# Local attention: alternating score products, stacked edge products, and a mask laid by ScalarE

## What was changed

1. The scores of a tile are one stage: for each pair of heads and each window, the product of the even head (partitions 0 to 63, into S[0]) is followed by that of the odd head (partitions 64 to 127, into S[1]). Before, all even heads came first, and the odd heads in a second block later in the step.
2. ScalarE copies the mask into the two banks (`lay_mask`) after VectorE has read the scores of the tile before, in place of TensorE's product with the identity. One product with the identity per bank stays, ahead of the loop.
3. The edge products take four heads at once: `pE` and `vE` stack the probabilities and values of four heads in the 128 partitions, with `pE` block-diagonal, so that 4 products (K = 128) replace 16 (K = 32). SyncE issues 7 transfers for `pT`, 4 for `pE` and 4 for `vE` where it issued 8 in all.
4. All engines' orders are new, and some lags: the edge products go from lag 5 to 4, `exps` from 5 to 4, `copy_weighed` from 6 to 5, `sum_exp` from 4 to 3, `turn` 0 to 2 from 2 to 3. TensorE's wait values for the scores are computed ahead of them (`ready`).

```diff
 
                     if v == 0:
-                        sp.wait_ge(pT_zero, 1)
+                        sp.wait_ge(pT_zero, 2)
                     sp.wait_ge(pd_set, 2 * (v + 1))
                     if v >= 1:
                         sp.wait_ge(weighed, 4 * v)
                     for w in range(QW):
                         for before in range(2):
-                            q = (w - before) % QW
-                            dst = pE[q * WIN:(q + 1) * WIN, :, :] if q > w else pT[q * WIN:(q + 1) * WIN, w, :, :]
-                            sp.dma_start(dst, pd[w * WIN:(w + 1) * WIN, 1 - before, :, :]).then_inc(pT_in, 16)
+                            if w - before >= 0:
+                                sp.dma_start(pT[(w - before) * WIN:(w - before + 1) * WIN, w, :, :],
+                                             pd[w * WIN:(w + 1) * WIN, 1 - before, :, :]).then_inc(pT_in, 16)
+                    if v % UN:
+
+                        heads = pd[0:WIN, 0, :, :].rearrange("p (a b k) i -> p a b k i", a=2, b=2)
+                        for k in range(QW):
+                            sp.dma_start(pE[k * WIN:(k + 1) * WIN, :, :, k, :], heads[:, :, :, k, :]).then_inc(pE_in, 16)
+
+                def stack_v(v):
+
+
+                    if v % UN:
+                        sp.wait_ge(v_copied, 2 * v)
+                        sp.wait_ge(weighed, 4 * v)
+                        vals = vb[P - WIN:P, v % UN - 1, :].rearrange("p (b k a d) -> p b k a d", b=2, k=QW, a=2)
+                        for k in range(QW):
+                            sp.dma_start(vE[k * WIN:(k + 1) * WIN, :, :, :], vals[:, :, k, :, :]).then_inc(vE_in, 16)
 
                 def next_wqkv(m):
 
@@ -365,12 +389,13 @@
                     if 0 <= n - lag < G * UN:
                         stage(n - lag)
 
+                do_tile(6, stack_v)
                 do_tile(6, spread_p)
                 do_tile(0, stage_tile)
                 do_tile(6, next_wqkv)
                 do_tile(11, next_wo)
                 do_tile(14, next_w1)
-                do_tile(14, next_w2)
+                do_tile(15, next_w2)
 
                     act.activation(rn[:, r.u % 2, :], n2[:, r.u % 2, :], ACT.Sqrt).then_inc(root_set, 1)
 
+                def lay_mask(t, q):
+
+                    act.wait_ge(opened, 2)
+                    wait(act, less_max, t.back(1), 2, q + 1)
+                    act.copy(S[q][:, :], maskb[:, 0 if t.u == 0 else 1, :, :].rearrange("p h j -> p (h j)"))\
+                        .then_inc(mask_set, 1)
...
                     act.copy(vb[:, n.u, c * 512:(c + 1) * 512], X[c][:, :]).then_inc(v_copied, 1)
 
-                do(at, 5, exps)
-                do(at, 1, square, 1)
-                do(at, 2, take_root)
                 do(at, 1, square, 2)
-                do_row(at, 11, gelu, 0)
-                do(at, 6, copy_weighed, 0)
                 do(at, 1, square, 3)
-                do(at, 6, copy_weighed, 1)
+                do(at, 4, exps)
                 do(at, 3, copy_turned, 0)
-                do_row(at, 11, gelu, 1)
+                do(at, 3, lay_mask, 1)
                 do(at, 3, copy_turned, 1)
                 do(at, 3, copy_turned, 2)
-                do_row(at, 10, scale_xn)
                 do(at, 3, copy_turned, 3)
+                do(at, 5, copy_weighed, 0)
                 do(at, 3, copy_v, 0)
+                do_row(at, 10, gelu, 0)
+                do_row(at, 11, gelu, 2)
                 do(at, 3, copy_v, 1)
-                do_row(at, 11, gelu, 2)
+                do(at, 5, copy_weighed, 1)
                 do(at, 0, square, 0)
+                do_row(at, 9, scale_xn)
+                do_row(at, 10, gelu, 1)
+                do(at, 0, square, 1)
+                do(at, 1, take_root)
+                do(at, 2, lay_mask, 0)
 
             run(act, step)
...
             pe.wait_ge(const_set, 3)
 
+            for q in range(2):
+                pe.matmul(S[q][:, :], identb[:, :], maskb[:, 0, :, :], start=True, stop=True, skip_group_check=True)\
+                    .then_inc(opened, 1)
+
...
 
                     tp = t.u % 2
-                    if q == 0:
-                        wait(pe, turned_copied, t, 4, 4)
-                    wait(pe, less_max, t.back(1), 2, q + 1)
-                    pe.matmul(S[q][:, :], identb[:, :], maskb[:, 0 if t.u == 0 else 1, :, :],
-                              start=True, stop=False, skip_group_check=True)
+                    ready(pe, t, 4, 4)
+                    ready(pe, t, 2, 2)
+                    pe.wait_ge(opened, 2)
+                    wait(pe, turned_copied, t, 4, 4)
+                    for q in (1,):
+                        wait(pe, mask_set, t, 2, q + 1)
                     for h in range(HP):
                         for w in range(QW):
-                            last = pe.matmul(S[q][w * WIN:(w + 1) * WIN, h * 2 * WIN:(h + 1) * 2 * WIN],
-                                             qT[64 * q:64 * q + 64, tp, h, w * WIN:(w + 1) * WIN],
-                                             kT[64 * q:64 * q + 64, h, t.u * P + w * WIN:t.u * P + (w + 2) * WIN],
-                                             start=False, stop=True, skip_group_check=True)
-                    last.then_inc(scored, 1)
-
-
-                def weigh_half(v, i, hq, first, edge):
-                    par, hp = i % 2, 4 * (i // 2) + hq
-                    out_ = O[i // 2][64 * par:64 * par + 64, hq * P:hq * P + (WIN if edge else P)]
-                    ch = slice((2 * hp + par) * DH, (2 * hp + par + 1) * DH)
-                    if edge:
-
-                        vals, probs = vb[P - WIN:P, v.u - 1, ch], pE[P - WIN:P, par * HP + hp, :]
-                    else:
-                        vals, probs = vb[:, v.u, ch], pT[:, :, par * HP + hp, :]
-                    return pe.matmul(out_, vals, probs, start=first and hq == 0, stop=True, skip_group_check=True)
+                            for q in range(2):
+                                last = pe.matmul(S[q][w * WIN:(w + 1) * WIN, h * 2 * WIN:(h + 1) * 2 * WIN],
+                                                 qT[64 * q:64 * q + 64, tp, h, w * WIN:(w + 1) * WIN],
+                                                 kT[64 * q:64 * q + 64, h, t.u * P + w * WIN:t.u * P + (w + 2) * WIN],
+                                                 start=False, stop=True, skip_group_check=True)
+                                if h == HP - 1 and w == QW - 1:
+                                    last.then_inc(scored, 1)
 
                 def weigh_edge(v):
                     if v.u == 0:
                         return
-                    wait(pe, pT_in, v, 16 * 2 * QW, 16 * 2 * QW)
+                    pe.wait_ge(pE_in, v.g * (16 * QW * (UN - 1)) + 16 * QW * v.u)
+                    pe.wait_ge(vE_in, v.g * (16 * QW * (UN - 1)) + 16 * QW * v.u)
                     wait(pe, oT_set, v.back(1), 2, 2)
-                    for hq in range(4):
-                        for i in range(4):
-                            last = weigh_half(v, i, hq, True, True)
-                            if hq == 3:
-                                last.then_inc(edge_done, 1)
+                    for i in range(4):
+                        par, b = i % 2, i // 2
+                        out_ = O[b][64 * par:64 * par + 64, :].rearrange("p (k t) -> p k t", k=QW)[:, :, 0:WIN]
+                        pe.matmul(out_, vE[:, b, par, :], pE[:, par, b, :, :], start=True, stop=True,
+                                  skip_group_check=True).then_inc(edge_done, 1)
+
+                def weigh_half(v, i, hq, first):
+                    par, hp = i % 2, 4 * (i // 2) + hq
+                    ch = slice((2 * hp + par) * DH, (2 * hp + par + 1) * DH)
+                    return pe.matmul(O[i // 2][64 * par:64 * par + 64, hq * P:(hq + 1) * P], vb[:, v.u, ch],
+                                     pT[:, :, par * HP + hp, :], start=first and hq == 0, stop=True,
+                                     skip_group_check=True)
 
                 def weigh(v):
-                    wait(pe, pT_in, v, 16 * 2 * QW, 16 * 2 * QW)
+                    wait(pe, pT_in, v, 16 * (2 * QW - 1), 16 * (2 * QW - 1))
                     wait(pe, v_copied, v, 2, 2)
                     wait(pe, oT_set, v.back(1), 2, 2)
...
                         last.then_inc(w2_done, 1)
 
+                do_row(at, 9, out_proj, 1)
+                do_row(at, 9, out_proj, 2)
+                do_row(at, 9, out_proj, 3)
+                do(at, 5, weigh)
+                do(at, 3, turn, 0)
                 do_row(at, 12, ffn_out, 1)
-                do_row(at, 9, out_proj, 1)
-                do_row(at, 10, turn_xn)
+                do_row(at, 9, turn_back)
+                do_row(at, 11, ffn_gate, 2)
+                do_row(at, 10, ffn_in, 0)
+                do(at, 3, turn, 1)
+                do(at, 3, turn, 2)
+                do_row(at, 12, ffn_out, 2)
                 do(at, 3, turn, 3)
                 do(at, 3, project_v, 0)
```

(99 more changed lines are left out.)

## What the kernel has to compute

```python
def local_attention(q, k, v):                 # q, k, v: (4, 16, 512, 64)
    ...
    bk2, bv2 = (look(bk), look(bv))           # each window's keys: the window before it and its own
    mask = (it < jb) | (it > jb + w) | (jb == -1)
    sim = jnp.einsum('bhwie,bhwje->bhwij', bq, bk2) * QK_SCALE
    sim = jnp.where(mask, -jnp.finfo(sim.dtype).max, sim)
    attn = jax.nn.softmax(sim, -1)
    out = jnp.einsum('bhwij,bhwje->bhwie', attn, bv2)
    ...
for i in range(DEPTH):                        # DEPTH = 6
    x = attn_layer(shift_tokens(x), Wqkv[i], q_scale[i], k_scale[i], Wo[i]) + x
    x = ffn_layer(shift_tokens(x), ln_g[i], ln_b[i], W1[i], b1[i], W2[i], b2[i]) + x
```

## Where the time went without the edit

| | before |
|---|---|
| median time (3 runs, 1902.84 to 1915.95) | 1906.18 us |
| profiled execution: time / span | 1895.3 / 1893.5 us |
| TensorE (PE) busy | 1718.3 us (91%) |
| VectorE (DVE) busy | 1434.1 us (76%) |
| ScalarE (ACT) busy | 1106.9 us (58%) |
| GpSimd (POOL) busy | 1132.4 us (60%) |
| TensorE weight loads (PEld) busy | 1008.3 us (53%) |
| granted TensorE clock, mean | 0.956 |
| one ScalarE copy of a 128x512 PSUM bank (L462) | 585 ns |
| one load of a ScalarE function table (L443) | 1283 ns |
| one issue of a pT or pE transfer until it lands, median | 2.0 us |
| idle before edge weights (L602), ended by pT transfers | 104.9 us in 53 waits |

### Its profile

The page is one execution under the profiler, slowest core; times in us unless marked ns, Lnnn a source line. Parts: engine busy times, 40 slices in busy tenths (PEclk is TensorE's granted clock), DMA queues, the critical chain, the costliest instruction groups (busy, mean ns, idle before and its releaser), DMA issues.

```text
span 1893.5 us, 56758 instructions
## 1 busy us (share of the span) xinstructions
PE 1718.3 (91%) x21700; PEld 1008.3 (53%) x21700; DVE 1434.1 (76%) x2549; ACT 1106.9 (58%) x1675; POOL 1132.4 (60%) x931
## 2 busy tenths in 40 slices
PE   4689999999999999999999999999999999999975
PEld 3245555555555555555555555555555555555543
DVE  5577886877878778878878787878888777778642
ACT  1365665656656656657656566566566565565531
POOL 5476665656666666666666666667567565656520
PEclk8699998999999999999999999999999999999887
DMA  3012111112211111221111211112121111211111
GB/s 108 6 30 49 45 45 27 39 27 57 56 49 33 34 39 45 66 49 28 39 38 45 59 49 36 28 39 52 52 57 37 29 40 38 50 27 39 35 26 31
DMA packets 72291, 79.49 MB, mean 42 GB/s; under 512 B 16254, under 2 KB 41980, under 8 KB 72060
## 3 DMA queue, kind: packets, MB, share of 16 engines
q1 hardware_dynamic: 72060, 75.91, 16.3%
HBM read 18.18 MB, written 1.05 MB: 10 GB/s over the span
## 4 chain that ended last, share of the span: by engine, by line
PE 63%; DVE 11%; SPq 9%; issue 8%; DMA 5%; ACT 2%; POOL 1%; DVEq 1%; POOLq 0%; ACTq 0%
PE px L554 15%; PE po L602 15%; SPq L337 9%; PE pm L634 8%; PE ps L586 6%; PE px L568 5%; PE px L574 4%; DMA pT<-pd 4%; PE pm L676 3%; PE pm L668 3%; DVE pd L796 2%; DVE t L847 2%; PE pm L659 2%; PE ps L582 1%; ACT sq L426 1%
## 5 line engine op out<-in xcount | busy, mean ns | idle before, releaser
L996 POOL TENSOR_TENSOR t<-t 128x1024 f32<-128x1024 f32 x192 | 453.2, 2360 | 20.2 <-DVE t L847 20.2
L554 PE MATMUL px<-wqkv,xstage 128*128 (+1 forms) x768 | 437.9, 654 | 22.2 <-DVE t L847 15.7
L832 DVE TENSOR_TENSOR t<-px,tab 128x512 f32<-128x512 f32 x384 | 263.8, 687 | 239.7 <-ACT sq L426 214.0
L1024 POOL TENSOR_TENSOR ex<-ex,rsum 128x1024 f32<-128x1024 f32 x96 | 182.6, 1903 | 388.0 <-DVE rsum L858 388.0
L1003 POOL TENSOR_TENSOR qkr<-t,rn 128x1024 f32<-128x1024 f32 x192 | 361.0, 1901 | 85.7 <-PE px L568 79.9
L426 ACT ACTIVATE sq<-px 128x512 f32<-128x512 f32 x384 | 226.6, 591 | 144.7 <-PE px L554 141.7
L847 DVE TENSOR_TENSOR t<-px,tab 128x512 f32<-128x512 f32 x384 | 261.2, 680 | 0.0
L586 PEld LDWEIGHTS ps<-kT,qT 64*32 64x32 f32 x12288 | 179.7, 107 | 113.3 <-issue 113.3
L568 PEld LDWEIGHTS px<-ident,qkr 128*128 128x128 f32 x1536 | 177.5, 142 | 109.9 <-issue 71.2
L602 PEld LDWEIGHTS po<-pT,vb 128*64 128x64 f32 x3072 | 189.9, 151 | 77.6 <-issue 77.2
L568 PE MATMUL px<-ident,qkr 128*128 128x128 f32 x1536 | 224.4, 279 | 7.5 <-DVE t L847 6.2
(11 more groups left out here) (124 smaller groups left out, 2144.7 us busy)
## 6 DMA issues: line engine op xcount, KB each, us to landing
pT<-pd SPq DMA_DIRECT2D x672, 64.0 KB, 2.0
wqkv<-in_L_ffn_Wqkv_dram SPq DMA_DIRECT2D x36, 256.0 KB, 3.0
xstage<-xst SPq DMA_DIRECT2D x96, 64.0 KB, 1.9
pE<-pd SPq DMA_DIRECT2D x96, 64.0 KB, 2.0
wo<-in_L_ffn_Wo_dram SPq DMA_DIRECT2D x6, 512.0 KB, 4.2
w<-in_L_ffn_W_dram SPq DMA_DIRECT2D x6, 341.0 KB, 3.5
x<-in_x_dram SPq DMA_DIRECT2D x4, 256.0 KB, 3.8
out_dram<-x SPq DMA_DIRECT2D x4, 256.0 KB, 2.6
```

Of the source, the lines that this page charges most:

```text
L554: pe.matmul(X[c % 2][:, :], xstage[:, p.u, :], w, start=True, stop=True).then_inc(qk_done, 1)
L832: dve.tensor_tensor(t1[:, r.u % 2, cs].rearrange("p (h d) -> p h d", d=DH), src, tb[:, c // 2, :].unsqueeze(1).to_broadcast([P, HP, DH]), ...
L996: pool.tensor_tensor(t1[:, n.u % 2, ks], t1[:, n.u % 2, ks], t2[:, ks], ALU.add)\
```

## Forecast, written ahead of the run

TensorE was taken as the bound, busy 472.5 of 500 us. Savings of 168 us less 48 us for queue waits leave 120 us: 1906 - 120 = 1786 us, range 1715 to 1860.

## Timing with the edit

Run time went up by 21.0%.

The changed kernel takes 2312.39 us (median of 4 runs, 2305.71 to 2314.89) against 1909.6 us before: 1.210 times as long, 95% interval 1.205 to 1.216. It was forecast 6% faster and became 21% slower.

The account below looks back on a forecast made before the run.

Parts of the forecast that it names:

- What leaves TensorE shortens the time: On TensorE, busy 472.5 of 500 us: work removed shortens the time until another engine or transfers bind; 168 us.
- The three terms: TensorE savings per tile: mask products 0.62 us, edge products 0.43 on average, scores 0.7; together 1.75 us.
- ScalarE and VectorE have room: VectorE would stand near 88% busy; ScalarE can take two bank copies, 1.2 us per tile, and more table loads.
- The price of the queue: SyncE queue, 15 issues instead of 8 per tile: waits of 1 to 4 us in three tiles of four; 48 us off.
- The release and the place: SyncE queue between one weighing and the next tile's edge product: 9 us plus 2 us landing, against 6.5 to 10 us work.
- The discount: TensorE's edge waits of 1 to 4 us fall partly in idle time, so only 0.5 us per tile was taken off.
- The other side: On TensorE, scores do not speed up and edge waits, 216 us, outweigh 101 us saved: 2021 us; slower 0.07.

## Review

### Why the prediction was wrong

The main cause of the outcome: the edge product waits for transfers that stand at the end of SyncE's queue, 494.7 us in 72 waits against 65.4 us before, and TensorE's clock is at half behind nearly each of them (the edge product took its half-clock time of 1.05 us in 69 of the 72). Putting the same transfers in another order, those of `pE` ahead of those of `pT` and all ahead of the staging of the next tile, and nothing else, took the changed kernel from 2312.39 to 1802.63 us.

1. *What leaves TensorE shortens the time: right.* With the 8 edge transfers left out, and their wait with them, the changed kernel took 1670.33 us beside 1892.56 us for the kernel before. The three terms were near: the mask products, 0.62 us per tile, are gone; the scores went from 2 x 1.03 to 1.51 us for 128 records (16.1 to 11.8 ns each; 0.55 us where 0.7 was estimated); the stacked edge products take 0.59 us at full clock (0.47 estimated). Per tile that is 0.62 + 0.55 + 0.75 x (1.05 - 0.59) = 1.5 us, 145 us over 96 tiles, of the 168 forecast.

   The Trainium skill, TensorE: Matmul & The Clock Gate, Part 3 (Packing small matmuls), says that small products in distinct row groups of the array run at the same time, and that a weight load overlaps a running product only when the row groups differ. The scores' 16.1 to 11.8 ns agree in direction, but fall short of twice the speed.

2. *ScalarE and VectorE have room: right.* ScalarE went from 1106.9 to 1224.1 us busy, and VectorE was busy for 452 of 500 us in the run without the edge transfers; TensorE was still the busiest there (484 of 500 us).

3. *The price of the queue: this is the step that failed.* The prediction saw the queue, with 15 issues and about 11 us, against 6.5 to 10 us of work on TensorE, called waits of 1 to 4 us possible in three tiles of four, and then took off 0.5 us per tile, 48 us. Measured were 494.7 us, 6.9 us in each of 72 tiles. TensorE's work was judged rightly (10.0 us in the tile whose edge starts at 1016.49 us), and so was one issue (0.58 to 0.64 us; 0.59 to 0.61 us over the run, although the row that it was read from, six issues in 4.47 us, gives 0.75). Two things were wrong.
   - The release and the place. It let the queue start at one weighing, 11 us ahead of the next tile's edge. In the trace of that tile the queue stands for 5.1 us more, until the value products end, because the staging ahead of the transfers waits for them; from there it is 12.45 us to the edge, so 17.6 us in all, and of its 10.0 us of work TensorE has only 5.2 us left. The wait is 7 us, not 1 to 4. Moving the transfers ahead of the staging alone gave 2110.73 us, with 4.2 us per wait left.
   - The discount. Even its own 1 to 4 us in 72 tiles are 72 to 288 us; that a good part would fall into time that is idle anyway rested on no row: before, TensorE was idle for only 27.5 of 500 us.

4. *The clock was left out.* After the 7.3 us wait the trace shows a granted clock of 0.50 for the next 4.7 us; the mean over the run fell from 0.956 to 0.851. With the same 19782 records TensorE was busy for 1717.4 us in the changed kernel and for 1549.5 us without the waits: 168 us, which eats all of the work that was saved. Over 72 waits that is 2.3 us each, and the products right behind a wait show it: the stacked edge product took 1.05 us, as much as the 16 small ones at full clock, where it takes 0.59 us without a wait, and the four query and key records behind it 3.78 us instead of 1.98. The Trainium skill, TensorE: Matmul & The Clock Gate, Part 1 (The HAM clock gate), says that a gate lets through half of the clock's pulses when TensorE has been idle; the 0.50 here agrees.

5. *The other side.* The prediction's sentence on how it could end slower named this mechanism, edge waits of 3 us and more, with a time of 2021 us and a chance of 0.07. The mechanism was right, although the scores did speed up, which that sentence ruled out; the waits were more than twice as long, and the chance was far too low for a term that it had priced at 1 to 4 us per tile.

The sum closes: span 2313.1 - 1893.5 = 419.6 us more, of which 420.5 are idle time on TensorE (429.3 us more at the edge products, a little less elsewhere) and -0.9 busy time, where saved work and lost clock cancel.

Stacking alone, put into the kernel before with its old orders, took 2085.45 us beside 1910.87 us, with 201.4 us of edge waits; undoing it alone in the changed kernel gave 2092.67 us, 220 us less and still 200 us above the kernel before. So neither the stacking nor the new order is the whole of it: both lengthen the way from the probabilities to the product that needs them.

### What to carry to other kernels

For each product that takes its data from a queue of transfers, write down what releases the queue's head, count the issues up to the one that is needed, and compare that with the consumer's work since the same release; an instruction ahead in the queue that waits for something else counts as well. Put the transfers in the order in which they are needed, ahead of an instruction that waits for something else: here these two moves together were worth 510 us. The order is a trade, for what stands last then waits, here the weighing with 85.4 us. And when a wait on TensorE is priced, add the time at half clock behind it, here 2.3 us for a wait of 6.9.

### What the runs showed of the hardware

An issue of one transfer held the SyncE queue for 0.59 us (`pT`), 0.60 us (`vE`) or 0.61 us (`pE`) in the median, whatever it moved: 64, 32 or 16 KB, and each landed 1.9 to 2.0 us after its issue. Fifteen of them are 9.7 us (2.51 + 4.58 + 2.58 in the tile whose edge starts at 1016.49 us), so a chain of many small transfers is paid by the number of issues. The Trainium skill, DMA: Bandwidth & Descriptors, Issuing engines are not separate DMA queues, calls the sequencer's time to initiate a transfer usually small relative to the transfer itself; for these sizes the trace shows 0.6 of some 2 us each, and in a row of 15 it is the larger part.
